# A graph network's product pass: the store follows two tiles behind the load on the sync queue, and an edge pass starts its gathers before the next weights are turned

## The chip, the cores and the metric

One core of one Trainium2 chip. The metric is the device time in microseconds of one execution of the whole program, lower is better. Engines are named as in the profile: PE is TensorE, DVE is VectorE, ACT is ScalarE, POOL is GpSimd, SP is the engine whose queue issues most of the DMAs.

## What is computed

`x` is 10000 x 512. A graph network of three layers works on its normalised rows, then a recurrent cell works on the sum; both are added to `x`:

```python
for l in range(3):
    h = x @ W[l].T                                   # product pass
    agg = segment_sum(h[src] * norm, dst) + b[l]     # edge pass: 20000 edges and a loop for each node
    x = relu(gamma[l] * (agg - mean) * rsqrt(var + eps) + beta[l])
...
x = x + gnn(layernorm(x))
x = x + cell(layernorm(x))       # a recurrence over the 10000 rows with four gates
```

The change touches the graph network alone. The recurrence behind it takes the larger part of the time and is the same in both kernels.

## The kernel before, in words

**Tiles.** The 10000 rows are 79 tiles of up to 128 rows (`USED = 79`, `FULL_TILES = 78`, the last has 16). `RING = 4` buffers of `rows_in` and of `stage` are used in turn; loops run over `QUADS = 19` groups of four tiles (`LATE = 76`), with the rest written out. `table` lies in HBM and holds the product of a layer, row for row, scaled for its node.

**First product pass** (`inputs()` on each engine). For tile n: SP loads 128 rows of `x` into `rows_in` (L464); DVE takes their statistics (`measure`, L576, L578); ACT takes the root (`root`, L781); DVE inverts it and normalises in place (`normalise`, L582, L584); PE transposes the tile into `turn_ps` (`turn_rows`, L906: "turning"); ACT rounds it to `gnn_high` (`heighten_rows`, L787); DVE takes the rest as `gnn_low` (`lower_rows`, L590); PE multiplies in 12 matmuls (`product`, L918); ACT writes the scaled result to `stage` (`publish`, L795: "staging") and keeps a copy scaled another way (`own`, L799); SP stores `stage` to `table` (L468).

The order of each engine's work is written out by hand. In its step n PE turns tile n+1 and then multiplies tile n. ACT rounds tile n+1, publishes tile n-1, keeps it, and takes the root of tile n+3. DVE measures tile n+3, takes `gnn_low` of tile n+1, and normalises tile n+2. SP waits for the turn of tile n, loads tile n+4 into the buffer that it leaves free, waits until tile n is staged, and stores tile n (`rows_ahead`). An engine takes its instructions in that order only; a wait holds up all behind it.

**Edge pass** (`edges(l)`, and `fetch` on POOL). For each tile of target nodes POOL gathers two windows of 128 edge rows from `table` by an indirect DMA (L533, 256 KB each), and in a few tiles more windows (L546, into a slot of `stage`). PE sums them by matmuls with a 0/1 matrix `choose` that DVE builds (L612, L932), DVE adds the node's own row (L633), PE turns the sum (L952), ACT keeps it (L838). The four buffers are three of their own for slots 0 to 2 and, for slot 3, the first two rows of `stage`. POOL may fill a slot when the sum of four tiles before is done.

**Between them.** The weights of the next layer, 1 MB in four loads (L460), go into `stage`, so SP issues them when all stores of the pass are through; PE turns them (`turn_weights`, L897), ACT and DVE split them (L775, L569). POOL waits for the stores (`table_stored`), then for the turned weights (`weights_turned`), and then begins with tile 0; ahead of tile 3 it also waits for `owned`, since that tile's gathers overwrite `stage`. The first edge pass turns the weights of the second layer, the second those of the third, and the third has none to turn.

**Later product passes** (`products(p)`) have no loads from `x`; their rows stay in SBUF.

`hold` is a wait followed by an increment of a semaphore that nothing waits for.

Of the kernel before, what the change touches and what calls it, by code (L numbers as in the profile page):

```python
# [12 lines left out]
P = 128  # L13
NODES = 10000
EDGES = 20000
D = 512
KT = D // P
# [3 lines left out]
USED = 79  # L21
ROWS = TILES * P
FULL_TILES = NODES // P
LAST_ROWS = NODES - FULL_TILES * P
# [10 lines left out]
def hold(eng, sem, value, passed):  # L35


    eng.wait_ge(sem, value)
    eng.sem_inc(passed, 1)
# [308 lines left out]
def graph_layers(nc, x, table, W, b, gamma, beta, t):  # L348
# [3 lines left out]
    with ctx:  # L352
        def sb(name, shape, dt):
            return ctx.enter_context(nc.sbuf_tensor(name, shape, dt))
# [4 lines left out]
        def sem(name):  # L359
            return ctx.enter_context(nc.semaphore(name))  # L360

        RING = 4
        QUADS = USED // RING
        LATE = QUADS * RING
        CHUNKS = QUADS + 2
        USES = [USED // RING + (1 if r < USED % RING else 0) for r in range(RING)]

        weights_high = sb("gnn_weights_high", [P, KT, D], FP32R)
        weights_low = sb("gnn_weights_low", [P, KT, D], FP32R)
        stage = sb("stage", [P, RING, D], FP32)  # L370
        moments = sb("gnn_moments", [P, KT, 2], FP32)
        vectors = sb("gnn_vectors", [P, 3, LAYERS, KT], FP32)
        scale = sb("gnn_scale", [P, KT], FP32)
        offset = sb("gnn_offset", [P, KT], FP32)
        row_stats = sb("row_stats", [P, RING, 6], FP32)
        row_moments = sb("row_moments", [P, RING, 2], FP32)
        std = sb("row_std", [P, RING, 1], FP32)
        with ExitStack() as products:
            def psb(name, shape, dt):
                return products.enter_context(nc.sbuf_tensor(name, shape, dt))  # L380

            rows_in = psb("rows_in", [P, RING, D], FP32)
# [26 lines left out]
        weights_turned = sem("gl_weights_turned")  # L409
# [3 lines left out]
        rows_loaded = [sem(f"gl_rows_loaded{r}") for r in range(RING)]  # L413
# [4 lines left out]
        rows_turned = sem("gl_rows_turned")  # L418
# [26 lines left out]
        passed = sem("gl_passed")  # L445
# [10 lines left out]
        @block.sync  # L456
        def _(sp):
            def load_weights(l):
                for c in range(KT):
                    sp.dma_start(stage[:, c, :], W[bass.ds(l, 1), c * P:(c + 1) * P, :].rearrange("l p i -> p (l i)")  # L460
                                 ).then_inc(weights_loaded, 16)

            def load_rows(n, r):
                sp.dma_start(rows_in[:, r, :], x[bass.ds(n * P, P), :]).then_inc(rows_loaded[r], 16)  # L464

            def store(p, n, r):
                hold(sp, staged, p * USED + n + 3, passed)
                sp.dma_start(table[bass.ds(n * P, P), :], stage[:, r, :]).then_inc(table_stored[r], 16)  # L468

            def store_all(p):  # L470
                with sp.Fori(0, QUADS) as i:
                    for r in range(RING):
                        store(p, i * RING + r, r)
                for n in range(LATE, USED):
                    store(p, n, n - LATE)

            load_weights(0)
            for r in range(RING):
                load_rows(r, r)
                sp.sem_inc(table_stored[r], 16)  # L480
            for k, array in enumerate((b, gamma, beta)):
                sp.dma_start(vector_rows[k * LAYERS * KT:(k + 1) * LAYERS * KT, :],
                             array.rearrange("l (k p) -> (l k) p", p=P)).then_inc(vectors_loaded, 16)

            def rows_ahead(first, last):
                with sp.Fori(first, last) as i:
                    for r in range(RING):
                        n = i * RING + r
                        hold(sp, rows_turned, n + 1, passed)
                        load_rows(n + RING, r)  # L490
                        store(0, n, r)

            rows_ahead(0, QUADS - 1)
            for n in range(LATE - RING, USED):
                r = n % RING
                if n + RING < FULL_TILES:
                    sp.wait_ge(rows_turned, n + 1)
                    load_rows(n + RING, r)
                elif n + RING == FULL_TILES:
                    sp.wait_ge(rows_turned, n + 1)  # L500
                    sp.dma_start(rows_in[0:LAST_ROWS, r, :], x[FULL_TILES * P:NODES, :]).then_inc(rows_loaded[r], 16)
                store(0, n, r)
            with sp.Fori(1, LAYERS) as l:
                for r in range(RING):
                    hold(sp, table_stored[r], l * (16 * USES[r]) + 16, passed)
                hold(sp, owned, l * USED + RING, passed)
                load_weights(l)
                store_all(l)
            store_all(LAYERS)
            for r in range(RING):  # L510
                sp.wait_ge(table_stored[r], (LAYERS + 1) * 16 * USES[r] + 16)

        @block.gpsimd
        def _(pool):
            extras = pool.alloc_register("pool_extras")
            pool.reg_mov(extras, 0)

            with pool.Fori(0, USED) as n:
                first = nc.gpsimd.value_load(t.first_edge_tile[0:1, bass.ds(n, 1)], min_val=0, max_val=LAST_EDGE_TILE)
                nc.gpsimd.tensor_copy(sources[:, bass.ds(n, 1), :].rearrange("p a s -> p (a s)"),  # L520
                                      t.src_i[:, bass.ds(first, WINDOW)]).then_inc(source_ready, 1)
                nc.gpsimd.tensor_copy(dst_here[:, bass.ds(n, 1), :].rearrange("p a s -> p (a s)"),
                                      t.dst_f[:, bass.ds(first, WINDOW)]).then_inc(source_ready, 1)
            pool.wait_ge(source_ready, 2 * USED)
            nc.gpsimd.tensor_tensor(dst_in_tile[:, :, :], dst_here,
                                    t.node_base[:, 0:USED].unsqueeze(2).to_broadcast([P, USED, WINDOW]),
                                    ALU.subtract).then_inc(dst_ready, 1)

            def fetch(l, n, r):
                done = l * USED + n  # L530
                hold(pool, sum_done, done + 1, passed)
                for s in range(WINDOW):
                    nc.gpsimd.indirect_dma_start(  # L533
                        out=gathered[r][:, s, :], out_offset=None, in_=table[:, :],
                        in_offset=bass.IndirectOffsetOnAxis(ap=sources[:, n, s:s + 1], axis=0),
                    ).then_inc(fetched[r][s], 16)
                more = nc.gpsimd.value_load(t.more_edge_tiles[0:1, n:n + 1], min_val=0, max_val=EDGE_TILES)
                with pool.If(more > 0):
                    first = nc.gpsimd.value_load(t.first_edge_tile[0:1, n:n + 1], min_val=0, max_val=LAST_EDGE_TILE)
                    with pool.Fori(0, more) as e:  # L540
                        seen = pool.snap(extras)
                        pool.wait_ge(x_used, seen + 1)
                        nc.gpsimd.tensor_copy(extra_source[:, :],
                                              t.src_i[:, bass.ds(beyond(nc, first, e), 1)]).then_inc(x_source, 1)
                        hold(pool, x_source, seen + 1, passed)
                        nc.gpsimd.indirect_dma_start(  # L546
                            out=extra, out_offset=None, in_=table[:, :],
                            in_offset=bass.IndirectOffsetOnAxis(ap=extra_source[:, 0:1], axis=0),
                        ).then_inc(x_fetched, 16)
                        pool.reg_add(extras, extras, 1)  # L550

            with pool.Fori(0, LAYERS) as l:
                for r in range(RING):
                    hold(pool, table_stored[r], l * (16 * USES[r]) + 16 * USES[r] + 16, passed)
                hold(pool, weights_turned, l * KT + 2 * KT, passed)
                for n in range(USED):
                    if n == RING - 1:
                        hold(pool, owned, l * USED + USED + RING, passed)
                    fetch(l, n, n % RING)

        @block.vector
        def _(dve):
# [82 lines left out]
            def edges(l):  # L645
# [11 lines left out]
                for r in range(RING):  # L657
                    tile(l, 0, r, False)
                with dve.Fori(1, QUADS) as i:
                    for r in range(RING):  # L660
                        tile(l, i, r, True)
                for n in range(LATE, USED):
                    total(l, n, n % 2)
                    if n + 2 < USED:
                        build(l, n + 2, (n + 2) % RING)
                    measure_quad(l, QUADS - 1, n - LATE)
                measure_quad(l, QUADS - 1, RING - 1)
# [1235 lines left out]
```

## Time and profile before

| | us |
|---|---|
| median of 3 runs | 4160.74 |
| lowest and highest | 4155.64, 4161.24 |
| the profiled execution | 4159.52 |
| its span, first to last instruction | 4157.5 |

| engine | busy us | share of the span |
|---|---|---|
| PE matmul | 3878.3 | 93% |
| PE weight load | 2901.7 | 70% |
| DVE | 2533.7 | 61% |
| ACT | 1715.8 | 41% |
| POOL | 723.1 | 17% |

The shares are means over stages with different limits. In time the stages are: tables of the graph until about 96 us, first product pass until 430, edge pass until 655, second product pass until 895, and again an edge pass, a product pass (until 1352) and the third edge pass (until 1575); the recurrence follows. A group of the profile is a line of the kernel with its engine, the tiles it writes and reads, and what ended the idle time before it ("<-").

### The profile page before, as it was taken

Reading aid. Unit: us, or ns where it says so; the run is one execution under the profiler, and the core shown is the slowest. Engines: PE = TensorE matmul, PEld = TensorE weight load, DVE = VectorE, ACT = ScalarE, POOL = GpSimd, SP = SyncE. Lnnn points to the kernel's source line nnn. Section 1 sums busy time; section 2 is a strip of 40 time slices with the busy share of each in tenths; the row PEclk is TensorE's granted clock in tenths of the full one; section 3 lists DMA queues with packets and bytes.
Section 4 is the critical chain, followed back from the end, with each engine's and each line's share of the span. In section 5 each row is a group of like instructions: output and inputs, shape, how many; then the busy total and the mean of one; then the engine's idle time right before and its main releaser. Section 6 shows DMA issues by size and latency. Waiting matters only on the chain.

```text
span 4157.5 us, 69116 instructions
## 1 busy us (share of the span) xinstructions
PE 3878.3 (93%) x16929; PEld 2901.7 (70%) x16930; DVE 2533.7 (61%) x6168; ACT 1715.8 (41%) x3820; POOL 723.1 (17%) x854
## 2 busy tenths in 40 slices
PE   7888898989899895799999999999999999999997
PEld 4666445854487344588888888888887888888885
DVE  6555575546655566678778755454554666666665
ACT  0455224532255227455555433333332444444443
POOL 0200571027500770200000000000000111111110
PEclk9999999999999998899999999999999999999998
DMA  0343573237522675633323221212221344444442
GB/s 22 109 131 134 170 208 103 93 122 206 154 95 94 195 207 211 186 112 117 123 107 123 106 88 70 88 71 88 75 84 69 121 137 137 139 140 138 137 137 83
DMA packets 189420, 512.28 MB, mean 123 GB/s; under 512 B 26068, under 2 KB 34608, under 8 KB 169120
## 3 DMA queue, kind: packets, MB, share of 16 engines
q1 hardware_dynamic: 149104, 379.67, 26.0%
q0 software_dynamic: 40240, 131.89, 11.1%
q14 instruction: 64, 0.52, 0.0%
q8 instruction: 12, 0.20, 0.0%
HBM read 304.59 MB, written 206.86 MB: 123 GB/s over the span
## 4 chain that ended last, share of the span: by engine, by line
PE 58%; DVE 1%; issue 0%; POOL 0%; DMA 0%; ACT 0%; SPq 0%; POOLq 0%; DVEq 0%; ACTq 0%
PE cell_ps L1725 24%; PE gate_ps L1704 21%; PE cell_ps L1732 10%; PE x_turn_ps L1693 1%; PE turn_all_ps L1716 1%; PE gate_ps L1711 0%; DMA zin<-w_c_in 0%; PE x_turn_ps L1711 0%; PE turn_all_ps L1711 0%; POOL before L1170 0%; PE cell_ps L1804 0%; DVE state_weights_low L1419 0%; DMA ce_x<-x_in 0%; ACT state_weights_high L1591 0%; POOL gates L1170 0%
## 5 line engine op out<-in xcount | busy, mean ns | idle before, releaser
L1725 PE MATMUL cell_ps<-state_weights_high,h_high 128*128 128x512 f32 x2528 | 914.8, 403 | 9.3 <-DVE state_weights_low L1419 7.5
L1725 PE MATMUL cell_ps<-state_weights_low,h_high 128*128 128x512 f32 x1856 | 727.2, 392 | 0.0
L1732 PE MATMUL cell_ps<-state_weights_high,h_low 128*128 128x512 f32 x1856 | 661.8, 391 | 0.0
L1611 ACT ACTIVATE gates<-before 128x384 f32<-128x384 f32 x632 | 332.3, 526 | 755.1 <-DVE before L1453 742.9
L1725 PEld LDWEIGHTS cell_ps<-state_weights_high,h_high 128*128 128x128 f32 x2528 | 477.6, 189 | 126.1 <-issue 8.3
L1704 PE MATMUL gate_ps<-x_weights_high,ce_x_high 128*128 128x512 f32 x1264 | 514.7, 407 | 12.9 <-DVE x_weights_low L1419 12.1
L1704 PE MATMUL gate_ps<-x_weights_low,ce_x_high 128*128 128x512 f32 x1264 | 500.1, 396 | 0.0
L1704 PE MATMUL gate_ps<-x_weights_high,ce_x_low 128*128 128x512 f32 x1264 | 499.1, 395 | 0.0
L533 POOL DMA_INDIRECT gathered<-table,sources x360 | 344.5, 957 | 857.8 <-issue 822.2
L932 PE MATMUL sum_ps<-gathered,choose 128*128 128x512 f32 x720 | 380.8, 634 | 32.5 <-DMA gathered<-table,sources 24.4
L918 PE MATMUL z_ps<-gnn_weights_high,gnn_high 128*128 128x512 f32 x948 | 382.2, 403 | 22.8 <-DVE gnn_low L600 22.2
L1732 PEld LDWEIGHTS cell_ps<-state_weights_high,h_low 128*128 128x128 f32 x1856 | 348.8, 188 | 75.9
L1725 PEld LDWEIGHTS cell_ps<-state_weights_low,h_high 128*128 128x128 f32 x1856 | 350.2, 189 | 59.5
L1413 DVE TENSOR_TENSOR zin<-gate_ps,gate_bias 128x512 f32<-128x512 f32 x316 | 218.5, 692 | 267.5 <-PE gate_ps L1704 265.4
L918 PE MATMUL z_ps<-gnn_weights_low,gnn_high 128*128 128x512 f32 x948 | 377.5, 398 | 0.0
L918 PE MATMUL z_ps<-gnn_weights_high,gnn_low 128*128 128x512 f32 x948 | 376.1, 397 | 0.0
L1453 DVE TENSOR_TENSOR before<-cell_ps,zin 128x512 f32<-128x512 f32 x316 | 217.9, 690 | 258.5 <-PE cell_ps L1732 239.1
L838 ACT ACTIVATE rows<-turn_ps 128x512 f32 (+1 forms) x237 | 141.5, 597 | 501.6 <-PE turn_ps L952 501.6
L1327 POOL TENSOR_TENSOR ce_gnn<-ce_gnn,ce_x 128x512 f32<-128x512 f32 x79 | 102.4, 1297 | 1315.7 <-DMA ce_x<-x_in 1315.7
L1606 ACT ACTIVATE squashed<-state 128x128 f32<-128x128 f32 x632 | 196.7, 311 | 249.3 <-DVE state L1444 248.5
L1453 DVE TENSOR_TENSOR before<-cell_ps,inputs 128x512 f32<-128x512 f32 x316 | 217.9, 690 | 133.8 <-PE cell_ps L1732 133.8
L1704 PEld LDWEIGHTS gate_ps<-x_weights_high,ce_x_high 128*128 128x128 f32 x1264 | 238.2, 188 | 63.0 <-DVE x_weights_low L1419 12.5
(247 smaller groups left out, 5802.5 us busy)
## 6 DMA issues: line engine op xcount, KB each, us to landing
table<-stage SPq DMA_DIRECT2D x316, 256.0 KB, 2.0
gate_in<-zin SPq DMA_DIRECT2D x79, 1024.0 KB, 3.9
inputs<-gate_in SPq DMA_DIRECT2D x79, 1024.0 KB, 4.8
ce_gnn<-table SPq DMA_DIRECT2D x79, 256.0 KB, 2.9
residual<-ce_gnn SPq DMA_DIRECT2D x79, 256.0 KB, 4.0
res<-residual SPq DMA_DIRECT2D x79, 256.0 KB, 2.7
rows_in<-x_in SPq DMA_DIRECT2D x78, 256.0 KB, 2.7
ce_x<-x_in SPq DMA_DIRECT2D x79, 224.0 KB
```

The costliest lines, as they stand in the source:

```text
L533: nc.gpsimd.indirect_dma_start(out=gathered[r][:, s, :], out_offset=None, in_=table[:, :], in_offset=bass.IndirectOffsetOnAxis(ap=sources[ ...
L838: nc.scalar.activation(t.rows[:, n, :], turn_ps[q][:, :], ACT.Copy).then_inc(turned_read, 1)
L918: last = nc.tensor.matmul(z_ps[q][:, :], rows[:, q, k * P:(k + 1) * P], weights[:, k, :], start=(k == 0 and part == 0), stop=(k == KT - 1 ...
L932: return nc.tensor.matmul(sum_ps[q][:, :], choose[:, r, s, :], gathered[r][:, s, :], start=(s == 0), stop=(s == WINDOW - 1), skip_group_ch ...
L1327: nc.gpsimd.tensor_tensor(gnn[:, q, :], gnn[:, q, :], xin[:, q, :], ALU.add).then_inc(sum_ready, 1)
L1413: nc.vector.tensor_tensor(zin[:, q, j * D:(j + 1) * D], gate_ps[j % 2][:, :], bias[:, j, :, :].rearrange("p g u -> p (g u)"), ALU.add).the ...
L1453: nc.vector.tensor_tensor(before[:, j, :, :].rearrange("p g u -> p (g u)"), cell_ps[j][:, :], given[:, q, j * D:(j + 1) * D], ALU.add).the ...
L1606: nc.scalar.activation(squashed[:, j, :], state[:, C, j * P:(j + 1) * P], ACT.Tanh).then_inc(squash_ready, 1)
L1611: nc.scalar.activation(gates[:, j, 0:3, :], before[:, j, 0:3, :], ACT.Sigmoid).then_inc(gates_ready, 1)
L1704: last = nc.tensor.matmul(gate_ps[j % 2][:, :], rows[:, q, k * P:(k + 1) * P], weights[:, k, j, :, :].rearrange("p g u -> p (g u)"), start ...
L1725: last = nc.tensor.matmul(cell_ps[j][:, :], h_high[:, kt, :], weights[:, kt, j, :, :].rearrange("p g u -> p (g u)"), start=(kt == 0 and pa ...
L1732: return nc.tensor.matmul(cell_ps[j][:, :], h_low[:, kt, :], weights_high[:, kt, j, :, :].rearrange("p g u -> p (g u)"), start=False, stop ...
```

## The change

On SP the first product pass is written with one step for each tile, `row_step`: wait for the turn of tile n, load tile n+4, then store tile n-2 (`LAG = 2`) in place of tile n. The first four tiles are written out, and the last two stores follow at the end. On POOL the wait for the turned weights goes from ahead of tile 0 to ahead of tile 3, in each of the three edge passes.

```diff
@@ -360,6 +360,7 @@
             return ctx.enter_context(nc.semaphore(name))
 
         RING = 4
+        LAG = 2
         QUADS = USED // RING
         LATE = QUADS * RING
         CHUNKS = QUADS + 2
@@ -482,24 +483,24 @@
                 sp.dma_start(vector_rows[k * LAYERS * KT:(k + 1) * LAYERS * KT, :],
                              array.rearrange("l (k p) -> (l k) p", p=P)).then_inc(vectors_loaded, 16)
 
-            def rows_ahead(first, last):
-                with sp.Fori(first, last) as i:
-                    for r in range(RING):
-                        n = i * RING + r
-                        hold(sp, rows_turned, n + 1, passed)
-                        load_rows(n + RING, r)
-                        store(0, n, r)
-
-            rows_ahead(0, QUADS - 1)
+            def row_step(n, r):
+                sp.wait_ge(rows_turned, n + 1)
+                if isinstance(n, int) and n + RING == FULL_TILES:
+                    sp.dma_start(rows_in[0:LAST_ROWS, r, :], x[FULL_TILES * P:NODES, :]).then_inc(rows_loaded[r], 16)
+                elif not isinstance(n, int) or n + RING < FULL_TILES:
+                    load_rows(n + RING, r)
+                if not isinstance(n, int) or n >= LAG:
+                    store(0, n - LAG, (r - LAG) % RING)
+
+            for n in range(RING):
+                row_step(n, n)
+            with sp.Fori(1, QUADS - 1) as i:
+                for r in range(RING):
+                    row_step(i * RING + r, r)
             for n in range(LATE - RING, USED):
-                r = n % RING
-                if n + RING < FULL_TILES:
-                    sp.wait_ge(rows_turned, n + 1)
-                    load_rows(n + RING, r)
-                elif n + RING == FULL_TILES:
-                    sp.wait_ge(rows_turned, n + 1)
-                    sp.dma_start(rows_in[0:LAST_ROWS, r, :], x[FULL_TILES * P:NODES, :]).then_inc(rows_loaded[r], 16)
-                store(0, n, r)
+                row_step(n, n % RING)
+            for n in range(USED - LAG, USED):
+                store(0, n, n % RING)
             with sp.Fori(1, LAYERS) as l:
                 for r in range(RING):
                     hold(sp, table_stored[r], l * (16 * USES[r]) + 16, passed)
@@ -552,9 +553,9 @@
             with pool.Fori(0, LAYERS) as l:
                 for r in range(RING):
                     hold(pool, table_stored[r], l * (16 * USES[r]) + 16 * USES[r] + 16, passed)
-                hold(pool, weights_turned, l * KT + 2 * KT, passed)
                 for n in range(USED):
                     if n == RING - 1:
+                        hold(pool, weights_turned, l * KT + 2 * KT, passed)
                         hold(pool, owned, l * USED + USED + RING, passed)
                     fetch(l, n, n % RING)
 
```

## Rows read from the trace of the kernel before

**Rows 1.** Stretches: us from:to, length, busy (x) by engine, clock, DMA share, GB/s.
```profile
116.00:430.00 314.00, 270.49 (x1262) 204.78 (x1260) 160.58 (x385) 168.34 (x313) 20.77 (x127) 1.00 0.39 127
```

**Rows 2.** Waits, first product pass: waiter, releaser: us, times, longest us.
```profile
DVE row_stats L576 <- DMA rows_in<-x_in: 118.1, 74, 2.8
...
PEld turn_ps L906 <- DVE rows_in L584: 67.8, 65, 1.9
```

**Rows 3.** Waits of the sync queue alone, same stretch.
```profile
SPq L39 <- ACT stage L795: 209.7, 77, 6.7
```

**Rows 4.** Timeline (start us, us, instruction [idle before <-releaser]), one round.
```profile
250.93 0.70 DVE L576 BATCH_NORM_STATS2 row_stats<-rows_in 128x6 f32<-128x512 f32 x1 [2.51 <-DMA rows_in<-x_in]
...
254.04 0.60 ACT L787 ACTIVATE gnn_high<-turn_ps 128x512 fp32r<-128x512 f32 x1 [1.76 <-PE turn_ps L906]
...
254.54 0.68 ACT L795 ACTIVATE stage<-z_ps,publish_scale 128x512 f32<-128x512 f32 x1
...
255.46 0.35 SPq L468 DMA_DIRECT2D table<-stage  x1
...
256.08 0.34 SPq L464 DMA_DIRECT2D rows_in<-x_in  x1
...
258.69 0.70 DVE L576 BATCH_NORM_STATS2 row_stats<-rows_in 128x6 f32<-128x512 f32 x1 [2.28 <-DMA rows_in<-x_in]
```

**Rows 5.** Timeline, TensorE and VectorE: tiles that waited for nothing, and the last.
```profile
122.06 0.60 PE L906 MATMUL turn_ps<-ident,rows_in 128*128 128x128 f32 x4
...
123.32 0.69 DVE L590 TENSOR_TENSOR gnn_low<-turn_ps,gnn_high 128x512 fp32r<-128x512 f32 x1 [2.33 <-ACT gnn_high L787]
...
124.24 0.55 DVE L584 TENSOR_SCALAR rows_in<-rows_in,row_moments,row_std 128x512 f32<-128x512 f32 x1 [0.15 <-DVE row_std L582]
...
125.30 0.60 PE L906 MATMUL turn_ps<-ident,rows_in 128*128 128x128 f32 x4
...
418.73 0.66 PE L906 MATMUL turn_ps<-ident,rows_in 128*128 128x128 f32 x4
...
422.02 0.60 PE L906 MATMUL turn_ps<-ident,rows_in 128*128 128x128 f32 x4
```

**Rows 6.** First edge pass: POOL's gathers by line (form, count, busy, mean, idle).
```profile
L533 POOL DMA_INDIRECT gathered<-table,sources x118 | 112.7, 955 | 35.9 <-issue 22.8 <-PE sum_ps L932 13.1
```

**Rows 7.** Timeline, TensorE: turns of two tiles of that pass without a wait between.
```profile
452.76 0.60 PE L952 MATMUL turn_ps<-ident,summed 128*128 128x128 f32 x4
...
454.92 0.60 PE L952 MATMUL turn_ps<-ident,summed 128*128 128x128 f32 x4
```

**Rows 8.** Timeline of SP's and POOL's queues at the three starts of an edge pass.
```profile
417.20 12.17 SPq L468 DMA_DIRECT2D table<-stage  x5
...
442.88 1.30 POOL L533 DMA_INDIRECT gathered<-table,sources  x1 [246.12 <-issue]
...
450.74 0.95 POOL L533 DMA_INDIRECT stage<-table,sources  x1 [0.30 <-issue]
...
887.19 3.13 SPq L468 DMA_DIRECT2D table<-stage  x2
...
903.87 0.94 POOL L533 DMA_INDIRECT gathered<-table,sources  x1 [255.95 <-issue]
...
912.56 0.95 POOL L533 DMA_INDIRECT stage<-table,sources  x1 [0.30 <-issue]
...
1343.82 8.29 SPq L468 DMA_DIRECT2D table<-stage  x4
...
1355.15 0.94 POOL L533 DMA_INDIRECT gathered<-table,sources  x1 [244.63 <-issue]
```

**Rows 9.** The tile rows_in, last line of its view.
```profile
DMA to landing us min/median/max: 2.0/2.7/5.1
```

**Rows 10.** Stretches with the weights' loads, first and second edge pass.
```profile
434.30:436.30 2.00, 0.00 (x0) 0.00 (x0) 0.00 (x0) 0.00 (x0) 0.00 (x0) 0.50 0.72 259
...
895.20:897.60 2.40, 0.00 (x0) 0.00 (x0) 0.00 (x0) 0.00 (x0) 0.00 (x0) 0.50 0.84 281
```

## The prediction, made before the changed kernel ran

> **What bounds the kernel now.** I read the stretches first, then who waits for whom, then one round of the timeline. The first product pass fills most of a stretch of 314 us, with TensorE busy for 270.5 of them although its clock is granted in full, and the DMA engines busy for 0.39 [rows 1]. So something makes TensorE wait that is neither its clock nor bandwidth. The waits say what: VectorE's statistics (L576) wait 118.1 us in all for the loads of `rows_in`, 74 times of 79 tiles, and TensorE's turning of a tile waits behind VectorE [rows 2]. The loads are late because the queue that issues them is: SP stands 209.7 us of 305 at waits for ScalarE's `stage` [rows 3], which is the store of tile n, and the load of tile n+5 is written behind it.
>
> One round shows the closed loop [rows 4]. A load lands and its statistics start at 250.93; through normalising and turning an earlier tile this lets ScalarE round `gnn_high` at 254.04; ScalarE publishes `stage` only after that, at 254.54; the store goes at 255.46, the next load behind it at 256.08, and its statistics start at 258.69. That is 7.76 us. The statistics come one tile at a time, but this loop carries two tiles (the statistics of one more stand between these two): 3.88 us for each.
>
> What would bind without it: where TensorE waited for nothing, turn follows turn after 125.30 - 122.06 = 3.24 us [rows 5]. The pass takes (422.02 - 122.06)/76 = 3.947 us per tile from the turn of tile 2 to that of tile 78, the last.
>
> In an edge pass the bound is POOL. A gather and the idle time before it are (112.7 + 35.9)/118 = 1.26 us [rows 6], two to a tile, so 2.52 us; its idle times are the fixed gap before an issue (13.1 us of them put down to TensorE's sums, of the same size as the others). TensorE can do a tile in 454.92 - 452.76 = 2.16 us [rows 7]. So the whole pass moves with the time at which POOL's row of gathers begins and with whatever stops it.
>
> **Part one, the lag of the store.** New order on SP: wait for the turn of tile n, load n+4, wait for the staging of n-2, store n-2. Nothing is added: the same 79 loads and 79 stores, and a plain wait without its increment in place of one with. The load no longer stands behind a staging. Does the store now wait for more than before? It stands behind the turn of tile n. But ScalarE rounds tile n before it publishes n-2, and so that turn is over anyway. The staging follows the turn by about 0.6 + 0.6 + 0.7 us (turning, rounding, publishing, [rows 4, 5]), and SP is through some 1 us later, before the next turn at 3.24 us. `stage` has four slots, so a slot is asked for again only four tiles on. At the end of the pass the last store still goes right after the last staging. At the start nothing changes, and I count no gain for the first two tiles.
>
> What is late next? Three candidates. The loads: from one turn to the turn three tiles later a landing and the 3.1 us from statistics to rounding (250.93 to 254.04), [rows 4]. With the landing's 2.7 us, at worst 5.1 [rows 9], and 0.4 us to issue that is 6.2 to 8.6 us for three tiles, or 2.1 to 2.9 per tile: under 3.24. VectorE and ScalarE: from the turn at 122.06 to the end of the next normalising at 124.24 + 0.55 it is 2.73 us [rows 5]: under 3.24 too, if the statistics are done ahead of it. TensorE itself: 3.24 us. So TensorE binds, and the pass from tile 2 to tile 78 becomes 76 x 3.24 = 246.2 us in place of 300.0: **53.7 us less**. The turns at 418.73 and 422.02 are 3.29 us apart, the first of them a little slower. At that rate it is 250.0, and 49.9 us less; I keep this as the lower end and take 3.24, since a turn that waited for nothing will now be the rule.
>
> **Part two, gathers before the weights are turned.** Now POOL waits for the stores and for the weights' turning, then gathers. After the change tiles 0 to 2, whose buffers are not the weights', need the stores only; the fourth tile waits for the weights. How early is that? The third edge pass has no weights to wait for: the last store is over on SP at 1343.82 + 8.29 = 1352.11, the first gather starts at 1355.15, 3.04 us later [rows 8]. By that gap the first two passes' gathers start at 417.20 + 12.17 + 3.04 = 432.4 and at 893.4 in place of 442.88 and 903.87. Six gathers take 7.6 us, so they are done before the weights are. The fourth tile then starts when the first starts now, not at 450.74 and 912.56: POOL is 7.86 and 8.69 us ahead. Can TensorE follow? Slot 0 is needed again for tile 4, two gathers and more after that; by then sum 0, whose data lies ready, has had 3 us and more. I charge nothing here. At 2.16 against 2.52 us a tile it keeps up. The third pass gains nothing.
>
> Against that stands the sharing of the DMA engines. The weights arrive at up to 281 GB/s [rows 10], and gathers of 262 kB every 1.26 us ask for 208 of these. They overlap from some 2 us after the first gather (the least landing, [rows 9]), when 2.0 x 259 = 518 kB of the first and 2.4 x 281 = 674 kB of the second weights are still to come [rows 10]. No row shows how the two share. If the weights lose nothing the delay is 0. If the gathers take all they ask for, 73 GB/s are left during their 7.6 us: the weights end some 5.3 and 5.5 us later. Nothing is nearer to one end, so I take the middle, 2.7 for each. The gain is 7.86 - 2.7 + 8.69 - 2.7 = **11.1 us**, between 16.5 and 5.7.
>
> No run here can show the next point before the change. The Trainium skill (DMA: Bandwidth & Descriptors, "Queues, rings and completion order") says that each DMA engine takes turns between the queues that have work for it, a packet at a time, so loads from SP and gathers from POOL would share evenly while both have work. That speaks against this part as far as it goes: 140 GB/s for the weights would make them 1.7 and 2.4 us late, the part would give 12.5 us, and the sum 66.2.
>
> **Sum.** 53.7 + 11.1 = 64.8 us. The profiled execution took 4159.5 us (span 4157.5, 2.0 around it), and 1.2 less than the median of 4160.7. All behind these passes is a chain that only moves. 4159.5 - 64.8 = 4094.7, say 4095.
>
> **Rivals.**
> *A wait takes the place of the one removed.* If loads land later than before, the statistics (0.69 us, with the aggregation some 0.9) fall between rounding and normalising, and VectorE's 2.73 us become 3.7 per tile. For it: VectorE takes its work in a fixed order. Against it: a load for tile n+3 leaves some 2.6 us before the turn of tile n, and VectorE takes up its next rounding 3.24 + 1.26 us after that turn (123.32 - 122.06, [rows 5]). Less the 0.9, a load may be 6.2 us on its way before this happens, and the longest took 5.1 [rows 9]. Then part one gives 76 x (3.947 - 3.7) = 19, with part two 30: 4130.
> *Part two doesn't do what it says.* The weights lose all that POOL wins (a delay of 8 us; the shares allow 5.5), or the fourth tile's wait resumes late. Then only part one is left: 4106.
> *Slower.* The loads slow each other and the stores down, since up to three are now under way at once. The loop of three tiles is a landing plus 3.5 us. To eat part two as well it would have to give (3.947 + 11.1/76) x 3 = 12.3 us, a landing of 8.8 us. At 9.8 us the tile takes 4.43, the pass is 37 us longer: 4186. Against it: 0.39 of the DMA engines' time is used now [rows 1], 0.48 at the new rate, and no load took over 5.1.
>
> **Chances.** The forecast 0.79, the first rival 0.08, the second 0.10, the slower one 0.01; 0.02 for something that cancels without my seeing where, half of it within 0.2% and half slower. The measurement can tell about 0.2%, 8 us, from no change. All but the last cases are faster: 0.97, 0.01, 0.02. For the range: best case 53.7 + 16.5 gives 4089, worst of the unknown costs 49.9 + 5.7 gives 4104; the second rival at 4106 lies just beyond, and three runs of the old kernel spread over 5.6 us, half of which I put on either side. That makes 4086 to 4109, and leaves out the first rival and the slower one.
>
> **What would show it.** In the changed kernel's profile: SP's loads follow turns and not stores; L576 waits for DMA only at the start; turns come 3.24 us apart, the last near 368; TensorE is busy for most of the pass, at full clock. POOL's first gather starts 3 us after the last store and its seventh some 13 us after that (10.5 from the two starts of now, 2.7 for the weights' delay). I would be wrong if turns stay over 3.5 us apart with VectorE as releaser, if landings of `rows_in` grow past 6 us, or if the seventh gather is not earlier than now, measured from the last store.

## The result, and the profile after

| | us |
|---|---|
| changed kernel, median of 4 runs | 4091.60 (4091.44 to 4091.84) |
| kernel before, 4 runs beside them | 4159.82 (4155.64 to 4161.24) |
| ratio | 0.9838, 95% interval 0.9821 to 0.9855 |
| profiled execution of the changed kernel, and its span | 4091.44, 4089.3 |

The forecast was 4095, in a range of 4086 to 4109, and faster with a chance of 0.97. The change takes 68.2 us off, 64.8 were forecast.

The stretch of the first product pass, by engine (columns as in [rows 1], which it answers to):

```profile
116.00:376.00 260.00, 257.93 (x1258) 209.99 (x1256) 161.47 (x385) 163.94 (x313) 22.26 (x127) 0.99 0.47 154
```

TensorE does the same 1260 or so instructions, and now they fill 258 of 260 us; the clock stays at 0.99. The DMA engines' share went from 0.39 to 0.47, since the same bytes go in less time. The waits in that pass, all engines, answer to [rows 2], and those of SP's queue to [rows 3]:

```profile
ACT gnn_high L788 <- PE turn_ps L907: 81.7, 77, 5.1
DVE gnn_low L591 <- ACT gnn_high L788: 70.0, 77, 3.7
...
DVE rows_in L585 <- DVE row_std L583: 11.5, 76, 0.2
```

```profile
SPq L465 <- PE turn_ps L907: 100.9, 72, 6.4
SPq L39 <- ACT stage L796: 62.4, 77, 2.9
```

VectorE's waits for loads (118.1 us) are gone from the list, and so are TensorE's waits for VectorE. ScalarE and VectorE now wait for TensorE; that is idle time of engines that are not the bound. SP waits for turns and, for a short time, for staging. The timeline of SP's queue and of TensorE's turns over one round (start, us; they answer to [rows 4, 5]):

```profile
140.73 0.35 SPq L469 DMA_DIRECT2D table<-stage  x1
142.70 0.35 SPq L465 DMA_DIRECT2D rows_in<-x_in  x1
143.97 0.35 SPq L469 DMA_DIRECT2D table<-stage  x1
145.93 0.34 SPq L465 DMA_DIRECT2D rows_in<-x_in  x1
```

```profile
141.91 0.60 PE L907 MATMUL turn_ps<-ident,rows_in 128*128 128x128 f32 x4
...
145.15 0.60 PE L907 MATMUL turn_ps<-ident,rows_in 128*128 128x128 f32 x4
...
368.37 0.60 PE L907 MATMUL turn_ps<-ident,rows_in 128*128 128x128 f32 x4
```

A load goes out 0.8 us after a turn begins (142.70 - 141.91), its turn just over, where before it went 0.62 us behind a store. Turns are 3.24 us apart, and the last is at 368.37 in place of 422.02.

The transitions: POOL's queue, SP's stores and the turning of the weights in the changed kernel (they answer to [rows 8]):

```profile
360.56 15.15 SPq L469 DMA_DIRECT2D table<-stage  x6
...
378.72 1.30 POOL L534 DMA_INDIRECT gathered<-table,sources  x1 [181.97 <-issue]
...
390.34 0.94 POOL L534 DMA_INDIRECT stage<-table,sources  x1 [4.06 <-issue]
...
831.71 0.94 POOL L534 DMA_INDIRECT gathered<-table,sources  x1 [244.69 <-issue]
...
843.26 0.95 POOL L534 DMA_INDIRECT stage<-table,sources  x1 [3.16 <-issue]
...
848.66 0.94 POOL L534 DMA_INDIRECT gathered<-table,sources  x1 [1.22 <-PE sum_ps L933]
```

```profile
384.78 1.97 PE L898 MATMUL weight_ps<-ident,stage 128*128 128x128 f32 x8 [10.22 <-DMA stage<-gnn_w_in]
...
844.07 6.53 PE L933 MATMUL sum_ps<-gathered,choose 128*128 128x512 f32 x8 [1.94 <-DVE choose L613]
```

The first gather comes 3.01 us after SP's last store is issued (375.71), as the 3.04 of the third pass had it; in the second pass it is 3.31. Then POOL stands 4.06 and 3.16 us at the wait for the weights, and in the second pass another 1.22 us for a sum, of which 0.3 is the usual gap.

**Where the 68.2 us come from.** Marks are the last turn of the first pass, the first matmul of each product pass, and the last store issued ahead of each edge pass:

| stretch | before | after | less |
|---|---|---|---|
| to the last turn of the first product pass | 422.02 | 368.37 | 53.65 |
| from there to the second product pass (first edge pass) | 243.57 | 236.04 | 7.53 |
| second product pass, to its last store | 224.73 | 223.99 | 0.74 |
| from there to the third product pass (second edge pass) | 237.86 | 230.36 | 7.50 |
| third product pass, to its last store | 223.93 | 225.36 | -1.43 |

That makes 68.0; the rest of the kernel is the same within 0.2 in these two profiles. That is chance: over the thirteen profiles of this document the part behind the third product pass's last store, where all these kernels have the same work, takes 2801.3 to 2806.7 us. So a difference of two or three us between whole times says little here, and the passes are compared by themselves below. The two small rows are TensorE's clock. It is granted at half, 1.2 GHz, when a product pass begins after 11 us of idle time, and matmuls start 0.43 us apart in place of 0.23 until it rises. Before, 11 and 7 matmuls went at that pace, after the change 7 and 14, at 0.2 us each. Nothing in the kernel differs there.

### The profile page after: what moved, and what is told of

It reads as the page before. It is cut to its first block, busy times and chain, and to the rows that moved or that the text cites. A ratio compares the mean times of both kernels' runs of the same rounds, so it can differ in the third digit from the quotient of the medians.

```text
span 4089.3 us, 69022 instructions
## 1 busy us (share of the span) xinstructions
PE 3859.1 (94%) x16928; PEld 2906.4 (71%) x16930; DVE 2532.1 (62%) x6168; ACT 1712.3 (42%) x3820; POOL 722.9 (18%) x854
## 4 chain that ended last, share of the span: by engine, by line
PE 59%; DVE 1%; issue 0%; DMA 0%; POOL 0%; ACT 0%; SPq 0%; POOLq 0%; DVEq 0%; ACTq 0%
PE cell_ps L1726 25%; PE gate_ps L1705 21%; PE cell_ps L1733 10%; PE x_turn_ps L1694 1%; PE turn_all_ps L1717 1%; PE gate_ps L1712 0%; DMA zin<-w_c_in 0%; PE x_turn_ps L1712 0%; PE turn_all_ps L1712 0%; PE cell_ps L1805 0%; POOL before L1171 0%; DVE state_weights_low L1420 0%; ACT state_weights_high L1592 0%; DMA ce_x<-x_in 0%; POOL gates L1171 0%
## 5 line engine op out<-in xcount | busy, mean ns | idle before, releaser
L1705 PEld LDWEIGHTS gate_ps<-x_weights_high,ce_x_high 128*128 128x128 f32 x1264 | 238.4, 189 | 64.6 <-DVE x_weights_low L1420 12.5
```

Source lines behind the costliest of these rows:

```text
L1705: last = nc.tensor.matmul(gate_ps[j % 2][:, :], rows[:, q, k * P:(k + 1) * P], weights[:, k, j, :, :].rearrange("p g u -> p (g u)"), start ...
```

## The experiments

Each was timed beside the kernel before; a median is given with the ratio to it and its interval. The edits are shown against the changed kernel, cut where "..." stands; experiments 2 and 5 make theirs in the kernel before. In what follows "a pass" is the time from the last store ahead of an edge pass to the first matmul behind it: 236.22 and 237.86 us before, 228.70 and 230.36 after.

**1. The store's lag alone.**

```diff
             with pool.Fori(0, LAYERS) as l:
...
+                hold(pool, weights_turned, l * KT + 2 * KT, passed)
                 for n in range(USED):
                     if n == RING - 1:
-                        hold(pool, weights_turned, l * KT + 2 * KT, passed)
```

> The changed kernel with POOL's wait for the turned weights put back ahead of tile 0: the store's lag alone. Theory (two independent parts; the old order on SP closed a loop of 7.7 us for two tiles, the new one leaves TensorE's 3.24 us as the bound): turn of tile 2 to turn of tile 78 takes 246.2 us as in the changed kernel, both edge passes as long as before, so about 53.7 us less than the kernel before, 4106, with 1 or 2 us either way from how long TensorE's clock stays at its lower level at the start of each pass. Rival (the parts help each other, early gathers also taking something off the first pass or the lag something off the edge passes): the pass not at 246 us, or a sum of the two parts alone that misses 68.2 us by over 3.

Measured: 4103.2 us, ratio 0.9870 (0.9855 to 0.9885), against 4157.0 of the kernel before beside it: 53.8 less. The last turn is at 368.94, the passes take 235.9 and 236.9 us.

**2. The early gathers alone**, the same lines moved in the kernel before.

> The kernel before with POOL's wait for the turned weights moved to ahead of tile 3, and SP's order left as it was. Theory: POOL's gathers bound an edge pass, so each of the first two passes ends about 7.5 us earlier: 15 less, 4145, the first product pass unchanged at 300 us from the turn of tile 2 to that of tile 78. Rival (TensorE's late first sum bounds the pass; then only the 3.2 us by which its first sum starts earlier count, less the weights' delay of about 1): 4 to 5 less, 4155. Second rival (the weights lose half of the bandwidth while the gathers run): a delay of their turning of 1.7 and 2.4 us and 12.5 less.

Measured: 4146.4 us, ratio 0.9973 (0.9964 to 0.9983): 10.6 less than 4157.0. The last turn is at 423.42, the passes take 230.5 and 231.6 us. The 5 us of the first rival are excluded by the passes, which are 5.8 and 6.2 us shorter. The 15 us are not reached either. Nearest is the second rival, 12.5 us: the passes give 12.0, with the weights' turning 1.8 us later than in the kernel before in both, where it had 1.7 and 2.4.

53.8 and 10.6 make 64.4, which misses the 68.2 us by 3.8, over the 3 that experiment 1's expectation allowed, and misses the 66.6 of the repeated runs (below) by 2.2. By its letter that speaks for the rival, parts that help each other. But the changed kernel's median is 4091.6 and 4091.8 in its two sets, and what moved is the median of the kernel before: 4159.8 and 4158.4 beside those, 4157.0 here. Experiment 3, timed beside the same 4157.0 and as fast as the changed kernel, is 65.3 less, 0.9 from 64.4. The passes say the same: 230.5 and 231.6 us here and 230.4 and 231.7 in the repeated changed kernel, and the first product pass is the same in experiment 1. So the parts add up within 1 us.

**3. A lag of one tile** (`LAG = 1`).

> The changed kernel with the store one tile behind the load, in place of two. The load of tile n+5 then stands behind the staging of tile n-1, which follows the turn of tile n+1 by 1.3 us, so it leaves some 1.9 us after that turn. Theory of the loop: 1.9 + 2.7 + 3.1 = 7.7 us now carry three tiles in place of two, 2.6 us a tile and under TensorE's 3.24: within 2 us of the changed kernel, 4092, with now and then a wait where a landing takes over 3.9 us. Rival (the lag itself is what buys time, each tile of it half): a tile at 3.6 us, 27 us more than the changed kernel, 4118.

Measured: 4091.7 us, ratio 0.9843 (0.9830 to 0.9857), the changed kernel's time. SP's queue and the turns in its timeline:

```profile
199.78 0.35 SPq L469 DMA_DIRECT2D table<-stage  x1
200.33 0.34 SPq L465 DMA_DIRECT2D rows_in<-x_in  x1
203.01 0.35 SPq L469 DMA_DIRECT2D table<-stage  x1
203.56 0.34 SPq L465 DMA_DIRECT2D rows_in<-x_in  x1
```

```profile
200.95 0.60 PE L907 MATMUL turn_ps<-ident,rows_in 128*128 128x128 f32 x4
204.19 0.60 PE L907 MATMUL turn_ps<-ident,rows_in 128*128 128x128 f32 x4
```

The load stands right behind a store again, 0.55 us after it, as in the kernel before, and yet turns are 3.24 us apart. What mattered was not the store ahead of the load, but how many tiles the closed loop carries. With three it is under TensorE's time, and a longer lag adds only slack. The 2.6 us a tile that the loop would take by itself can't be seen here, since TensorE's 3.24 bind first. These rows settle a smaller point too. The change also turns SP's `hold` into a plain wait. From a store to the next load it is 0.62 us with `hold` [rows 4] and 0.55 us here without, which is 0.07 of the 0.71 us that a tile gains.

**4. and 5. Eight matmuls of twelve, new and old order.**

```diff
-                parts = ((high, weights_high), (high, weights_low), (low, weights_high))
+                parts = ((high, weights_high), (high, weights_low), (low, weights_high))[:2 if isinstance(p, int) and p == 0 else 3]
...
-                                                start=(k == 0 and part == 0), stop=(k == KT - 1 and part == 2))
+                                                start=(k == 0 and part == 0), stop=(k == KT - 1 and part == len(parts) - 1))
```

The first product pass leaves out the four matmuls of `gnn_low` with the high part of the weights, and with them that part of the product. The later passes have all twelve.

> The changed kernel without the four matmuls of the low part of the rows with the high part of the weights in the first product pass, so that part of the product is left out there and TensorE's floor falls from 3.24 to about 2.3 us a tile. Theory (TensorE alone bounds the new pass, next are VectorE's and ScalarE's chain at 2.73 us and the loads at 2.1 to 2.9): a tile at 2.8 us, 76 x 0.44 = 33 less than the changed kernel, 4058. Rival (the loads are next to late already): a tile at 3.1 us or more, under 11 less, with waits for DMA.

> The same four matmuls left out of the first product pass of the kernel before, its order on SP untouched. Theory (SP's order closes a loop that the product is not in): a tile stays at 3.9 us and the time within 4 us of the kernel before, 4160, TensorE just waits more. Rival (TensorE or its share of the work sets the old pass too): up to 4 x 0.233 x 79 = 74 less, 4086.

Measured: 4061.9 us with the new order, ratio 0.9774 (0.9758 to 0.9791), and 4156.6 with the old, ratio 1.0002 (0.9992 to 1.0011). The same work taken away is worth about 30 us in the one, where 33 were expected, and nothing in the other. The turns of the new order, a little on, and the last of the old, with its waits for loads (waiter, releaser: us, times, longest us):

```profile
203.60 0.66 PE L907 MATMUL turn_ps<-ident,rows_in 128*128 128x128 f32 x4 [0.29 <-DVE rows_in L585]
206.44 0.66 PE L907 MATMUL turn_ps<-ident,rows_in 128*128 128x128 f32 x4 [0.31 <-DVE rows_in L585]
...
336.90 0.66 PE L907 MATMUL turn_ps<-ident,rows_in 128*128 128x128 f32 x4 [0.37 <-DVE rows_in L585]
```

```profile
423.88 0.66 PE L906 MATMUL turn_ps<-ident,rows_in 128*128 128x128 f32 x4 [0.37 <-DVE rows_in L584]
...
DVE row_stats L576 <- DMA rows_in<-x_in: 119.5, 74, 2.7
```

Turns are 2.84 us apart: VectorE's and ScalarE's chain, forecast at 2.73 from [rows 5], is what is late next, and no load is waited for. In the old order the last turn is at 423.88, and statistics wait 119.5 us for loads, as they did with the whole product (118.1).

**6. and 7. One and two tiles gathered ahead of the wait** (`n == 1` and `n == 2` in place of 3 for the weights' wait).

> The changed kernel with POOL's wait for the turned weights ahead of tile 1: one tile's gathers run before it in place of three. Theory (POOL bounds the edge pass, 2.5 us a tile, and the gathers delay the weights by sharing): two tiles fewer are 5.0 us later in each of two passes, less what the smaller sharing gives back, about 1 in each: 8 more than the changed kernel, 4100, and the weights' turning within 0.5 us of the kernel before, measured from the last store. Rival (only the first sum's earlier start counts): within 2 us of the changed kernel, since tile 0 is there in time either way.

> The same with two tiles ahead of the wait. Theory: one tile fewer, 2.5 us later in each of two passes, less up to 0.7 each for the weights: 4 more than the changed kernel, 4096, between it and the one with one tile. Rival: no different from the changed kernel.

Measured: 4098.7 us, ratio 0.9861 (0.9844 to 0.9877), with one; 4097.5, ratio 0.9855 (0.9838 to 0.9871), with two, where 4100 and 4096 were expected. The runs of the two overlap (4098.1 to 4099.9, 4093.7 to 4098.6), so their order rests on the passes: with one tile 233.2 and 236.4 us, with two 231.9 and 235.4, with three 229.9 and 231.2 (means, below). So the time does follow the number of tiles, but in the second pass the second tile is worth less than the third. The profile with two says where, in POOL's queue:

```profile
840.29 0.95 POOL L534 DMA_INDIRECT gathered<-table,sources  x1 [0.30 <-issue]
851.50 0.94 POOL L534 DMA_INDIRECT gathered<-table,sources  x1 [10.27 <-issue]
```

TensorE had turned the last weights by 848.3, but POOL's next gather came 3.2 us later; with the wait ahead of tile 1 or tile 3 the same step took 1.0 and 1.1 us, and in the first pass of this profile 1.0. It is the fifth gather of a pass, and in the second and third edge pass that one has a gap of 1.5 to 1.9 us ahead of it in every kernel that doesn't wait there, in place of 0.3.

**8. and 9. The next weights out of the gathers' way.** The two halves of the weights go into `summed` and `choose`, which are free between the passes, and POOL waits for no weights. In the first form (the first pass is shown) the second half is loaded ahead of the last store:

```diff
+        beside = [summed[:, 0, :], summed[:, 1, :], choose_flat[:, 0:D], choose_flat[:, D:2 * D]]
...
+            load_weights(1, beside, (0, 1))
             for n in range(USED - LAG, USED):
+                if n == USED - 1:
+                    sp.wait_ge(z_done, USED + 2)
+                    load_weights(1, beside, (2, 3))
                 store(0, n, n % RING)
...
-                        hold(pool, weights_turned, l * KT + 2 * KT, passed)
```

In the second form it is loaded behind it:

```diff
             for n in range(USED - LAG, USED):
-                if n == USED - 1:
-                    sp.wait_ge(z_done, USED + 2)
-                    load_weights(1, beside, (2, 3))
                 store(0, n, n % RING)
+            load_weights(1, beside, (2, 3))
```

> The changed kernel with the weights of layers 2 and 3 loaded into the buffers of summed and choose, which are free then, instead of stage: two of the four chunks before the last stores, two when the last product is done, so they land before the gathers run, and POOL waits for no weights at all. Theory (what the gathers lost in the changed kernel is POOL's pause ahead of tile 3, 4.06 and 3.16 us in place of 0.3, and POOL bounds the pass): 3.8 + 2.9 = 6.6 us less, 4085. Rival (something else bounds the pass by then, such as the sums at the lower clock level or the turning of the weights): 0 to 3 us less. A third way: it is the sharing of DMA engines that cost, and the gathers themselves become quicker; then their landing falls from now.

> As weights_beside, but the last two chunks of the weights are loaded behind the last store in place of ahead of it. In weights_beside the first gather came 4.5 and 4.3 us after the last store was issued, where the changed kernel has 3.0 and 3.3, and that store itself was issued about 0.7 us later. Theory (the weights' loads that stood ahead of the last store delayed it and its landing, and so the gathers): the first gather at 3.0 to 3.4 us again, a pass 1.7 to 2 us shorter, 4083 to 4084. Rival (the passes were short of the expected gain for another reason, such as the lower clock level): the same as weights_beside, 4087.

> The kernel of weights_beside once more, to be compared on one chip with the other two: 4.2 us less than the changed kernel, as its medians had it.

> The changed kernel once more, as the comparison for the other two: 4091 to 4092, a ratio of 0.984 to the kernel before.

Measured for the first form: 4087.4 us, ratio 0.9829 (0.9815 to 0.9842), where 4085 was expected, and again 4084.1, ratio 0.9821 (0.9808 to 0.9835). The second form: 4082.2 us, ratio 0.9820 (0.9806 to 0.9833). Beside these two the changed kernel had 4091.8, ratio 0.9841 (0.9827 to 0.9854). So the first form gains 4.2 us by its first median and 7.7 by its second, which was expected to repeat the 4.2. Its two passes together take 454.3 and 455.3 us, 6.8 and 5.9 less than the five profiles with the weights in `stage` (below), near the 6.6 of the expectation; of its rivals the 0 to 3 us is excluded. The runs of the second form (4081.1 to 4085.3) and of the changed kernel (4090.3 to 4093.4) don't meet: it is 9.6 us under the changed kernel. Between the two forms the runs overlap. POOL's queue in the second form, first pass:

```profile
378.52 1.30 POOL L538 DMA_INDIRECT gathered<-table,sources  x1 [181.97 <-issue]
...
386.48 0.94 POOL L538 DMA_INDIRECT stage<-table,sources  x1 [0.30 <-issue]
```

The pause is gone, and the first gather comes 3.0 us after the last store, where in the first form it was 4.5 (4.2 the second time). Its passes take 225.4 and 227.3 us, against 227.0 and 227.4 for the first pass and 227.3 and 227.9 for the second in the first form. So the first pass gains the 1.7 to 2 us that were expected, and the second 0.6 at most, although its first gather comes 0.8 to 1.4 us sooner too: it loses 0.7 us between its seventh and its last gather. Why is not shown.

## Why the prediction was right

**The loop, and its end.** Right in mechanism and numbers. Without the lag 3.95 us a tile, with it 3.24, 53.8 us in experiment 1, and 53.65 in the changed kernel, where 53.7 were forecast. That SP's order set the old pace is shown by experiments 1 and 5: SP's order changed alone gave the 53.8 us, and a third of the product left out gained nothing. That TensorE sets the new one is shown by experiment 4, which also confirms what is late next and that the loads are not. The model of the loop (7.7 us, divided by the tiles it carries) passed its test in experiment 3, where the lag of one gave the same time as two, where the rival had half of the gain.

**The gathers.** The mechanism was right and two of its terms were mis-sized. The sum of them was 11.1 us; the profile of the changed kernel has 15.0. But its passes were the shortest of their kind: 459.1 us for the two, where four other profiles have 460.5 to 462.2. Over all five profiles that gather three tiles ahead with the weights in `stage` (the changed kernel twice, experiments 2, 3, 4) the passes take 229.9 and 231.2 us, over the three that gather none ahead (before, experiments 1 and 5) 235.9 and 237.5: a gain of 5.9 + 6.3 = 12.2 us. By medians it is 10.6 (experiment 2) and 11.6 (the changed kernel against experiment 1, of another set of runs).
The first term is the weights' delay. I took 2.7 us a pass, the middle between nothing and 5.3 to 5.5. In the same profiles TensorE begins to turn the weights 7.7 and 8.6 us after the last store where nothing is gathered beside the loads, and 9.2 and 9.9 where it is: 1.5 and 1.3 us. With one tile gathered ahead it was 8.7 and 9.5, still 0.9 late in both, where experiment 6 had expected 0.5 at most. So the sum should have been 16.5 - 2.8 = 13.7. The seventh gather is 6.5 and 7.1 us earlier in these means, which makes 13.5 and agrees. In the changed kernel it comes 11.6 us after the first in both passes, where "some 13 us" was set as the sign. My upper bounds were worked out from too low a rate: 281 GB/s [rows 10] is a mean over 2.4 us in which the DMA engines were busy for 0.84, not the most that they move (last section). Even with the 281, the sum redone gives 5.1 and 5.6 us in place of 5.3 and 5.5, which changes neither the middle nor the range.

The Trainium skill (DMA: Bandwidth & Descriptors, "Queues, rings and completion order") has each DMA engine take turns between the queues, a packet at a time. The even share that the prediction made of it gave 1.7 and 2.4 us, which was nearer than my middle in both passes, by little in the second. No run shows the shares themselves: the traces have the sum of the traffic, not which queue had how much of it.

The second term is TensorE's following, at which I charged nothing, because sum 0 would have 3 us. Its data did lie ready, but it needs `choose`, which VectorE builds only after the weights, and it began at half clock: in the row at 844.07 above eight matmuls take 6.53 us, where [rows 7] have four and a turn in 2.16, and the stretches view of the changed kernel has the clock at 0.55 there and at 1.00 after it (columns as in [rows 1]):

```profile
844.00:850.50 6.50, 6.43 (x9) 2.70 (x10) 1.44 (x3) 0.00 (x0) 3.85 (x6) 0.55 0.49 128
850.50:857.00 6.50, 6.50 (x26) 3.54 (x25) 3.78 (x8) 1.79 (x3) 4.56 (x6) 1.00 0.69 197
```

So tile 4's gather waited 1.22 us in place of 0.3 in the second pass (0.88 and 1.23 in the two passes of experiment 2). Over the five profiles that wait is 0.5 us above the 0.3 in the first pass and 0.9 in the second; from the seventh to the last gather 0.5 and 0.8 us are lost in the means, and 13.5 becomes 12.2. No run tells how much of the wait is `choose` and how much the clock.

That 11.1 came as near to 12.2 as it did is in part luck: the delay was taken 2.6 us too large in all, and the following, left out, cost 1.3.

**The rivals.** No wait took the place of the old one in the first pass: landings of `rows_in` stayed at 1.7, 2.6 and 4.7 us (least, median, most), and no statistics waited. Nor did the loads slow each other: the median before was 2.7, the longest 5.1 [rows 9]. Part two did what it says.

**The sum.** 68.2 us were measured, and 66.6 when the changed kernel ran again. The 64.8 are short by 1.8 to 3.4 us, while the runs of the kernel before spread over 5.6. By the stretches, the 53.7 of the first pass and the 12.2 of the gathers make 65.9, so the gathers' term was 1.1 us short. What the 68.2 has beyond that is the short passes of the profiled execution; the 66.6 lies nearer to 65.9 than the part behind the passes varies.

## What to carry to other kernels

Where an in-order queue holds a load behind a store, draw the closed loop from one landing to the next and divide it by the tiles it carries: one tile more of lag only pays until the next bound, and here one was as good as two. Take away some of the work that you believe is the bound; if the time doesn't move, the bound is elsewhere, here in the order of a queue. A buffer shared between two users costs a wait at the hand-over, which a buffer that lies idle then may save.

## What was not expected of the hardware

**A mean over a burst is not the most that the DMA engines move.** The weights alone came at 259 to 281 GB/s over some 2 us, with the DMA engines busy for 0.72 and 0.84 of it [rows 10]. In the changed kernel, where gathers run beside them, one microsecond each of the stretches view (columns as above, the last three are clock, DMA share and GB/s):

```profile
381.00:382.00 1.00, 0.00 (x0) 0.00 (x0) 0.00 (x0) 0.00 (x0) 0.70 (x2) 0.50 0.98 188
382.00:383.00 1.00, 0.00 (x0) 0.00 (x0) 0.00 (x0) 0.00 (x0) 0.69 (x2) 0.50 0.97 332
383.00:384.00 1.00, 0.00 (x0) 0.00 (x0) 0.00 (x0) 0.00 (x0) 0.78 (x1) 0.50 0.91 332
384.00:385.00 1.00, 0.22 (x1) 0.22 (x2) 0.00 (x0) 0.00 (x0) 0.92 (x1) 0.50 1.01 393
```

The engines are busy nearly all the time and move 188 to 393 GB/s, 311 in the mean of the four. That is more than 281, but it doesn't show that two queues move more than one. Single microseconds with the weights alone, in the kernel before and in experiment 1, are as high:

```profile
433.00:434.00 1.00, 0.00 (x0) 0.00 (x0) 0.00 (x0) 0.00 (x0) 0.00 (x0) 0.50 0.92 348
...
380.00:381.00 1.00, 0.00 (x0) 0.00 (x0) 0.00 (x0) 0.00 (x0) 0.00 (x0) 0.50 0.95 365
```

My upper bound for the delay took 281 as the most that there is; the DMA share beside it said that it wasn't.

**TensorE's clock at a start is worth a microsecond either way.** It is at 1.2 GHz after each idle stretch of some 10 us, and when it rises differs from pass to pass: the first 7, 11 or 14 matmuls of a product pass went at the slow pace in the two profiles compared above, and the other profiles lie in about the same range. A single profile can't tell gains under 2 us apart here, and the two small rows of the table above are put down to this and not to the change.

**A gap behind a wait.** A gather that has 1.5 us of its own ahead of it paid 3.2 us when a wait stood there too (experiment 7, second pass); without the gap, in the first pass, the same wait cost 1.0. What the gap is, the profile doesn't say; it is put down to "issue".
